# Unread TensorE products in chosen gaps, seven PSUM banks instead of eight, and a new order of steps

**Profile.** One profiled execution on the slowest core, in us unless ns is written; L12 is line 12 of the kernel. 1 busy time (PEld: TensorE's weight loads), 2 busy tenths in 40 slices (PEclk: granted clock), 3 DMA queues, 4 the chain that ended last, 5 costly groups with the idle time before them and its releaser, 6 DMA issues.

```text
span 275.7 us, 6972 instructions; the slowest of 8 cores (268.7 to 275.7 us)
## 1 busy us (share of the span) xinstructions
PE 230.0 (83%) x2607; PEld 179.3 (65%) x2607; DVE 201.2 (73%) x446; ACT 177.2 (64%) x523; POOL 124.8 (45%) x142
## 2 busy tenths in 40 slices
PE   0299668898987899987979998679898899599995
...
DVE  5798699855999945677696365989955599975553
...
PEclk9999779999999999996665699979999999979999
...
GB/s 140 180 274 22 106 0 2 2 2 0 0 2 83 36 2 2 0 4 0 2 0 2 0 4 0 34 26 1 59 2 4 0 2 39 78 0 2 2 4 38
DMA packets 7122, 7.99 MB, mean 29 GB/s; under 512 B 889, under 2 KB 4786, under 8 KB 7090
## 3 DMA queue, kind: packets, MB, share of 16 engines
...
q10 hardware_dynamic: 576, 0.66, 1.1%
...
## 4 chain that ended last, share of the span: by engine, by line
PE 41%; POOL 22%; DVE 16%; ACT 9%; issue 8%; DMA 3%; POOLq 0%; SPq 0%; ACTq 0%; DVEq 0%
POOL sums L968 10%; PE bank L1492 6%; ACT probs L1090 4%; PE bank L1689 4%; PE bank L1640 4%; PE bank L1539 4%; POOL parts L980 3%; PE bank L1557 3%; PE bank L1589 3%; PE bank L1753 3%; DMA x_sb<-in_L_attn_x_dram 3%; PE bank L1608 2%; PE bank L1524 2%; POOL parts L974 2%; PE bank L1727 2%
## 5 line engine op out<-in xcount | busy, mean ns | idle before, releaser
L960 POOL TENSOR_TENSOR rstd<-rstd,neg_half 128x2 f32<-128x2 f32 x14 | 10.1, 724 | 120.5 <-DVE rstd L1346 120.5
L968 POOL TENSOR_TENSOR sums<-sums,neg_half 128x8 f32<-128x8 f32 x32 | 55.8, 1743 | 2.7
L1090 ACT ACTIVATE probs<-bank,neg_max 128x128 f32<-128x128 f32 x128 | 45.5, 395 | 2.3 <-DVE neg_max L1282 2.3
L1390 DVE TENSOR_TENSOR parts<-bank,rope 128x1024 f32<-128x1024 f32 x32 | 38.5, 1213 | 0.0
L1753 PE MATMUL bank<-ident,parts 128*128 128x128 f32 x128 | 22.0, 301 | 11.0 <-POOL parts L980 7.1
L1090 ACT ACTIVATION_READ_ACCUMULATOR probs<-bank,neg_max 128x1 f32 x128 | 30.1, 235 | 0.0
L1753 PEld LDWEIGHTS bank<-ident,parts 128*128 128x128 f32 x128 | 15.5, 153 | 16.3 <-issue 10.2
L1156 ACT ACTIVATE squares<-bank 128x512 f32<-128x512 f32 x32 | 18.6, 610 | 10.8 <-PE bank L1492 10.4
L1282 DVE TENSOR_REDUCE neg_max<-bank 128x4 f32<-128x512 f32 x32 | 21.0, 685 | 5.8 <-PE bank L1557 5.7
L1492 PE MATMUL bank<-wqkv_hi,h_hi 128*128 128x512 f32 x48 | 21.4, 447 | 3.1 <-ACT h_hi L1139 2.9
L1589 PE MATMUL bank<-ident,probs 128*128 128x128 f32 x128 | 20.8, 294 | 2.9 <-ACT probs L1090 2.8
...
## 6 DMA issues: line engine op xcount, KB each, us to landing
...
```

The lines of the kernel that those rows point to most:

```text
L968: nc.gpsimd.tensor_tensor(sums[:, u], sums[:, u], neg_half[:], ALU.pow).then_inc(sems["norms_ready"], 1)
L1090: last = nc.scalar.activation(probs[:, u, row], bank[:, P * n:P * (n + 1)], ACT.Exp, bias=neg_max[:, u, row:row + 1], accum_out=prob_sum[: ...
L1390: nc.vector.tensor_tensor(parts[:, u].rearrange("p o (h d) -> p o h d", d=LOCAL_D), bank[:].rearrange("p (o h d) -> p o h d", o=1, d=LOCAL ...
```

**Starting point.**

- median of 3 runs: 277.37 us (275.61 to 291.14)
- the profiled execution: 277.66 us
- its span on the slowest core (core 7): 275.7 us
- spans of the cores: 268.7 to 275.7 us
- mean granted TensorE clock of the cores: 0.926 to 0.956
- PE busy on core 7: 230.0 us (83%), 2607 products
- DVE, ACT, POOL busy on core 7: 201.2, 177.2, 124.8 us

**Task.**

```python
def reference(x, ...):                       # x: 16 x 256 x 128, f32
    x = x + 0.5 * local_ffn(layernorm(x))
    x = x + full_attention(layernorm(x))
    x = x + 0.5 * local_ffn(layernorm(x))
    return x

def local_ffn(x):                            # two layers, the same weights both times
    for l in range(2):
        q, k, v = split(shift_token(x) @ wqkv[l], 3)     # 8 heads of 64
        q, k = l2norm(q) * qs[l], l2norm(k) * ks[l]
        q, k = rotary_xpos(q, k)
        x = x + local_attention(q, k, v, window=64) @ wo[l]
        h = layernorm(shift_token(x)) * lg[l] + lb[l]
        a, g = split(h @ w1[l] + b1[l], 2)               # 341 columns each
        x = x + (a * gelu(g)) @ w2[l] + b2[l]
    return x

def full_attention(x):                       # causal, 16 heads of 8
    q, k, v = x @ Wq + bq, x @ Wk + bk, x @ Wv + bv
    s = where(causal, q @ k.T / sqrt(8), -inf)
    return (softmax(s) @ v) @ Wo + bo
```

**Change tried.** It has five parts. One: the kernel's own results use 7 PSUM banks; the eighth is `unread`, into which 82 bf16 products of a zero 128x128 and a zero 128x512 are written at chosen places of PE's list, and which nobody reads. An entry `UNREAD.0.0.0.0.14` stands for 14 of them just before the next step. Of the 82, 19 stand ahead of the first three steps, 23 from the end of phase 4 through phase 5, and 14 around `STATE.0.6`; the last one is in phase 8. Two: both sequences of x go first, one on the queue of SyncE and one on that of ScalarE; the weights of q and v go on SyncE's, those of k on ScalarE's. Three: clearing of buffers for later phases is a step `CLEAR` of VectorE's list instead of a part of its start, and GpSimd's pads and full masks are separate steps. Four: the local mask is half as large, and the identity in bf16 is made by ScalarE. Five: all engines' lists are in a new order.

```diff
-BANKS = 8
+BANKS = 7
...
 PE_TEXT = """
-STATE.1.0.0.0.0 STATE.0.0.0.0.1 Q.1.0.3.0.0 COLS.0.0.0.0.2 Q.1.0.0.0.3 Q.1.0.2.0.2 Q.1.0.1.0.1 FOLD.0.0.0.0.4
...
+UNREAD.0.0.0.0.14 STATE.1.0.0.0.0 UNREAD.0.0.0.0.3 STATE.0.0.0.0.1 UNREAD.0.0.0.0.2 Q.1.0.0.0.0 Q.1.0.2.0.1 Q.1.0.1.0.2
...
+S.1.5.2.0.132 UNREAD.0.0.0.0.4 S.1.5.0.0.6542 LNT.0.4.1.0.1 VALF.1.4.0.0.0 UNREAD.0.0.0.0.4 S.1.5.1.0.5306 QF.0.4.1.0.2
+QF.0.4.3.0.1 QF.0.4.0.0.5 QF.0.4.2.0.0 VALF.0.4.0.0.3 MT.1.5.1.1.6 MT.1.5.0.1.4 UNREAD.0.0.0.0.5 E.1.5.0.0.36
+UNREAD.0.0.0.0.2 S.0.5.1.0.2051 E.1.5.1.0.34 UNREAD.0.0.0.0.1 E.1.5.2.0.60 UNREAD.0.0.0.0.1 S.0.5.2.0.4235 E.1.5.3.0.1
...
 SP_TEXT = """
-LOAD.0.0.0.0.0 LOAD.0.0.1.0.0 LOAD.0.0.2.0.0 LOAD.0.0.5.0.0 LOAD.0.0.7.0.0 LOAD.0.0.8.0.0 LOAD.0.0.11.0.0 LOAD.0.0.9.0.0
+LOAD.0.0.0.0.0 LOAD.0.0.2.0.0 LOAD.0.0.4.0.0 LOAD.0.0.5.0.0 LOAD.0.0.7.0.0 LOAD.0.0.8.0.0 LOAD.0.0.11.0.0 LOAD.0.0.9.0.0
...
+        zeros = sb("zeros", [P, 512], BF16)
...
         banks = [psum(f"bank{n}") for n in range(BANKS)]
+        unread = psum("unread")
...
-                nc.gpsimd.memset(ident_b[:], 0.0)
-                nc.gpsimd.memset(mask_local[:], 0.0).then_inc(cleared, 1)
+                general, first = mask_local[:, 1:2], mask_local[:, 0:1]
+                nc.gpsimd.memset(general, 0.0).then_inc(cleared, 1)
...
-            for m in (1, 2):
-                cols = slice(INNER * m, INNER * (m + 1))
-                act.dma_start(raw_qkv[:, 0, cols], a["L0_ffn_wqkv"][0, :, cols]).then_inc(entry_loaded[m], 16)
+            act.dma_start(x_sb[1][:], x_dram[1]).then_inc(x_loaded[1], 16)
+            cols = slice(INNER, 2 * INNER)
+            act.dma_start(raw_qkv[:, 0, cols], a["L0_ffn_wqkv"][0, :, cols]).then_inc(entry_loaded[1], 16)
...
-            act.wait_ge(cleared, 1)
+            act.wait_ge(cleared, 2)
+            nc.scalar.activation(ident_b[:], ident[:], ACT.Copy)
...
+            def clear():
+
+                nc.vector.memset(val_full[:], 0.0).then_inc(zeroed, 1)
+                nc.vector.memset(spaced[:], 0.0)
...
+            nc.vector.memset(zeros[:], 0.0).then_inc(zeros_set, 1)
...
-            pe.wait_ge(cleared, 2)
+            pe.wait_ge(zeros_set, 1)
             for step, part in PE_ORDER:
+                for _ in range(UNREAD.get((step, part), 0)):
+                    nc.tensor.matmul(unread[:], zeros[:, 0:P], zeros[:], start=True, stop=True)
+                if (step, part) == PE_ORDER[0]:
+                    pe.wait_ge(cleared, 2)
```

More of the change, by code:

```diff
@@ L136 @@
     "MT": (DVE, PE, DVE), "Y": (ACTE,), "VAL": (PE, ACTE), "VALF": (PE, ACTE), "R": (PE, ACTE),
-    "QF": (PE, ACTE, DVE), "T": (PE, ACTE), "COLS": (PE, DVE), "FOLD": (PE, DVE), "MASKS": (POOL,), "S": (PE,), "E": (PE,)}
+    "QF": (PE, ACTE, DVE), "T": (PE, ACTE), "COLS": (PE, DVE), "FOLD": (PE, DVE), "MASKS": (POOL,), "CLEAR": (DVE,), "S": (PE,), "E": (PE,)}
 SQUARE, PRODUCT, SUMS, ADDS, NORMS, SCALING = 1, 2, 3, 4, 5, 6
 PE_TEXT = """
-STATE.1.0.0.0.0 STATE.0.0.0.0.1 Q.1.0.3.0.0 COLS.0.0.0.0.2 Q.1.0.0.0.3 Q.1.0.2.0.2 Q.1.0.1.0.1 FOLD.0.0.0.0.4
@@ new lines @@
+VAL.1.0.1.0.3 VAL.0.0.0.0.4 Q.1.0.3.0.5 Q.0.0.3.0.6 COLS.0.0.0.0.0 VAL.1.0.0.0.4 Q.0.0.0.0.1 Q.0.0.2.0.3 VAL.0.0.1.0.0
+FOLD.0.0.1.0.4 FOLD.0.0.0.0.0 Q.0.0.1.0.2 R.1.0.0.0.5 FOLD.0.0.2.0.4 UNREAD.0.0.0.0.2 R.1.0.1.0.6 UNREAD.0.0.0.0.2
+R.1.0.2.0.1 S.1.1.0.0.56 UNREAD.0.0.0.0.6 R.1.0.3.0.3 UNREAD.0.0.0.0.1 T.1.1.0.0.6 S.1.1.1.0.31 R.0.0.2.0.2 T.1.1.1.0.5
+V.1.1.0.0.2 R.0.0.1.0.5 T.1.1.2.0.1 V.1.1.0.2.0 T.1.1.3.0.3 R.0.0.3.0.1 R.0.0.0.0.5 V.1.1.1.0.3 S.0.1.1.0.15 V.1.1.1.2.0
+S.0.1.0.0.62 WO.1.2.0.0.3 T.0.1.2.0.4 LNH.1.2.0.0.3 T.0.1.3.0.1 T.0.1.0.0.2 V.0.1.1.0.4 LNT.1.2.0.0.3 T.0.1.1.0.6
@@ new lines @@
+V.0.1.1.2.0 W1.1.2.0.0.1 V.0.1.0.0.6 W1.1.2.1.0.4 W1.1.2.2.0.2 V.0.1.0.2.0 W2.1.2.0.0.1 WO.0.2.0.0.6 Q.1.2.0.0.1
+LNH.0.2.0.0.6 Q.1.2.3.0.2 Q.1.2.1.0.4 VAL.1.2.1.0.3 Q.1.2.2.0.5 LNT.0.2.0.0.6 VAL.1.2.0.0.1 W1.0.2.0.0.4 W1.0.2.1.0.1
+W1.0.2.2.0.6 UNREAD.0.0.0.0.2 W2.0.2.0.0.1 R.1.2.0.0.6 Q.0.2.0.0.1 R.1.2.1.0.4 Q.0.2.1.0.2 Q.0.2.3.0.0 VAL.0.2.1.0.5
+VAL.0.2.0.0.3 Q.0.2.2.0.4 R.1.2.3.0.1 R.1.2.2.0.3 S.1.3.0.0.65 S.1.3.1.0.13 UNREAD.0.0.0.0.5 T.1.3.0.0.5
+UNREAD.0.0.0.0.2 R.0.2.0.0.0 T.1.3.1.0.6 T.1.3.2.0.3 R.0.2.1.0.5 V.1.3.0.0.2 S.0.3.0.0.5 R.0.2.3.0.4 T.1.3.3.0.1
@@ new lines @@
+V.0.5.1.2.0 V.0.5.0.2.0 V.0.5.2.0.3 V.0.5.3.0.5 V.0.5.2.2.0 Q.1.6.2.0.0 V.0.5.3.2.0 Q.1.6.0.0.6 OT.0.6.0.0.5 Q.1.6.1.0.3
+WOF.0.6.0.0.5 Q.1.6.3.0.2 VAL.1.6.0.0.0 VAL.1.6.1.0.5 UNREAD.0.0.0.0.11 STATE.0.6.0.0.0 UNREAD.0.0.0.0.3 R.1.6.0.0.0
+Q.0.6.0.0.2 Q.0.6.1.0.3 VAL.0.6.0.0.6 R.1.6.1.0.0 Q.0.6.2.0.5 R.1.6.2.0.1 S.1.7.0.0.40 R.1.6.3.0.1 Q.0.6.3.0.2
+VAL.0.6.1.0.6 S.1.7.1.0.31 UNREAD.0.0.0.0.1 T.1.7.0.0.0 UNREAD.0.0.0.0.3 R.0.6.1.0.4 T.1.7.1.0.5 T.1.7.2.0.1 R.0.6.0.0.0
+V.1.7.0.0.4 S.0.7.0.0.50 T.1.7.3.0.3 R.0.6.2.0.6 V.1.7.1.0.1 R.0.6.3.0.3 V.1.7.0.2.0 V.1.7.1.2.0 S.0.7.1.0.63
@@ new lines @@
+WO.1.8.0.0.1 LNH.1.8.0.0.1 T.0.7.0.0.3 T.0.7.2.0.0 T.0.7.1.0.4 T.0.7.3.0.6 V.0.7.0.0.3 LNT.1.8.0.0.1 V.0.7.1.0.0
+V.0.7.0.2.0 W1.1.8.1.0.1 W1.1.8.2.0.6 V.0.7.1.2.0 W1.1.8.0.0.4 WO.0.8.0.0.1 W2.1.8.0.0.4 LNH.0.8.0.0.1 Q.1.8.0.0.4
+VAL.1.8.0.0.6 Q.1.8.2.0.0 Q.1.8.1.0.1 LNT.0.8.0.0.6 W1.0.8.0.0.4 Q.1.8.3.0.6 R.1.8.0.0.3 W1.0.8.2.0.5 W1.0.8.1.0.4
+VAL.1.8.1.0.1 R.1.8.1.0.0 UNREAD.0.0.0.0.1 S.1.9.0.0.50 W2.0.8.0.0.4 R.1.8.3.0.4 Q.0.8.1.0.0 Q.0.8.2.0.6 Q.0.8.0.0.3
+VAL.0.8.1.0.2 Q.0.8.3.0.1 R.1.8.2.0.0 T.1.9.0.0.2 VAL.0.8.0.0.4 S.1.9.1.0.3 T.1.9.1.0.5 V.1.9.0.0.6 R.0.8.1.0.5
@@ L173 @@
+R.0.8.0.0.4 T.1.9.2.0.3 V.1.9.0.2.0 S.0.9.0.0.54 R.0.8.2.0.2 T.1.9.3.0.0 V.1.9.1.0.2 R.0.8.3.0.0 T.0.9.1.0.5 V.1.9.1.2.0
+S.0.9.1.0.30 T.0.9.0.0.4 WO.1.10.0.0.5 V.0.9.0.0.4 LNH.1.10.0.0.5 T.0.9.2.0.0 T.0.9.3.0.3 V.0.9.1.0.0 V.0.9.0.2.0
+LNT.1.10.0.0.5 V.0.9.1.2.0 WO.0.10.0.0.4 W1.1.10.0.0.5 LNH.0.10.0.0.4 W1.1.10.1.0.0 W1.1.10.2.0.3 W2.1.10.0.0.2
+LNT.0.10.0.0.4 W1.0.10.0.0.3 W1.0.10.1.0.4 W1.0.10.2.0.0 W2.0.10.0.0.3
 """
 ACT_TEXT = """
[L175 removed]
@@ new lines @@
+Q.0.0.2.1.0 VAL.0.0.1.1.0 READY.0.0.17.0.0 READY.0.0.10.0.0 READY.0.0.14.0.0 READY.0.0.7.0.0 READY.0.0.18.0.0
+READY.0.0.12.0.0 R.1.0.0.1.0 R.1.0.1.1.0 READY.0.0.8.0.0 Q.0.0.1.1.0 TABLE.0.0.0.0.1 X.1.1.0.1.0 R.1.0.3.1.0 R.1.0.2.1.0
+X.1.1.1.1.0 T.1.1.0.1.0 R.0.0.2.1.0 T.1.1.1.1.0 X.1.1.2.1.0 X.1.1.3.1.0 T.1.1.2.1.0 R.0.0.1.1.0 T.1.1.3.1.0 R.0.0.3.1.0
+R.0.0.0.1.0 V.1.1.0.3.0 READY.0.0.21.0.0 V.1.1.1.3.0 X.0.1.2.1.0 X.0.1.3.1.0 X.0.1.0.1.0 T.0.1.2.1.0 T.0.1.3.1.0
+X.0.1.1.1.0 LNT.1.2.0.1.0 T.0.1.0.1.0 T.0.1.1.1.0 V.0.1.1.3.0 TABLE.0.0.0.0.2 W1.1.2.0.1.0 W1.1.2.1.1.0 W1.1.2.2.1.0
@@ new lines @@
+V.0.1.0.3.0 SPLIT.1.2.0.0.0 Q.1.2.0.1.0 Q.1.2.3.1.0 Q.1.2.1.1.0 Q.1.2.2.1.0 LNT.0.2.0.1.0 VAL.1.2.0.1.0 W1.0.2.0.1.0
+W1.0.2.1.1.0 W1.0.2.2.1.0 SPLIT.0.2.0.0.0 Q.0.2.0.1.0 R.1.2.0.1.0 VAL.1.2.1.1.0 Q.0.2.1.1.0 R.1.2.1.1.0 Q.0.2.3.1.0
+VAL.0.2.1.1.0 VAL.0.2.0.1.0 Q.0.2.2.1.0 R.1.2.3.1.0 R.1.2.2.1.0 TABLE.0.0.0.0.1 X.1.3.0.1.0 X.1.3.1.1.0 X.1.3.2.1.0
+T.1.3.0.1.0 T.1.3.1.1.0 R.0.2.0.1.0 R.0.2.1.1.0 X.1.3.3.1.0 T.1.3.2.1.0 R.0.2.3.1.0 T.1.3.3.1.0 R.0.2.2.1.0 X.0.3.1.1.0
+V.1.3.0.3.0 X.0.3.0.1.0 V.1.3.1.3.0 X.0.3.2.1.0 X.0.3.3.1.0 T.0.3.0.1.0 T.0.3.1.1.0 T.0.3.2.1.0 T.0.3.3.1.0 V.0.3.0.3.0
@@ new lines @@
+V.0.3.1.3.0 LNT.1.4.0.1.0 TABLE.0.0.0.0.2 W1.1.4.0.1.0 W1.1.4.1.1.0 W1.1.4.2.1.0 LNT.0.4.0.1.0 LNT.1.4.1.1.0
+W1.0.4.2.1.0 W1.0.4.1.1.0 W1.0.4.0.1.0 QF.1.4.3.1.0 QF.1.4.0.1.0 QF.1.4.2.1.0 QF.1.4.1.1.0 LNT.0.4.1.1.0 VALF.1.4.0.1.0
+QF.0.4.1.1.0 QF.0.4.0.1.0 QF.0.4.2.1.0 QF.0.4.3.1.0 VALF.0.4.0.1.0 TABLE.0.0.0.0.1 Y.1.5.3.0.0 Y.1.5.0.0.0 Y.1.5.1.0.0
+Y.1.5.4.0.0 Y.1.5.2.0.0 Y.1.5.5.0.0 Y.1.5.9.0.0 V.1.5.0.1.0 Y.1.5.7.0.0 Y.1.5.10.0.0 V.1.5.1.1.0 Y.1.5.6.0.0 Y.1.5.8.0.0
+Y.1.5.11.0.0 V.1.5.3.1.0 V.1.5.2.1.0 Y.0.5.3.0.0 Y.0.5.0.0.0 Y.0.5.9.0.0 OT.1.6.0.1.0 Y.0.5.2.0.0 Y.0.5.1.0.0
@@ new lines @@
+Y.0.5.4.0.0 Y.0.5.5.0.0 Y.0.5.10.0.0 Y.0.5.7.0.0 V.0.5.0.1.0 Y.0.5.6.0.0 V.0.5.1.1.0 Y.0.5.8.0.0 Y.0.5.11.0.0
+STATE.1.6.0.1.0 V.0.5.2.1.0 SPLIT.1.6.0.0.0 V.0.5.3.1.0 Q.1.6.2.1.0 OT.0.6.0.1.0 Q.1.6.0.1.0 VAL.1.6.0.1.0 Q.1.6.1.1.0
+Q.1.6.3.1.0 STATE.0.6.0.1.0 SPLIT.0.6.0.0.0 Q.0.6.0.1.0 R.1.6.0.1.0 VAL.1.6.1.1.0 Q.0.6.1.1.0 R.1.6.1.1.0 VAL.0.6.0.1.0
+R.1.6.2.1.0 Q.0.6.2.1.0 R.1.6.3.1.0 Q.0.6.3.1.0 X.1.7.0.1.0 X.1.7.1.1.0 X.1.7.2.1.0 T.1.7.0.1.0 R.0.6.1.1.0 T.1.7.1.1.0
+R.0.6.0.1.0 X.1.7.3.1.0 VAL.0.6.1.1.0 T.1.7.2.1.0 T.1.7.3.1.0 X.0.7.1.1.0 R.0.6.2.1.0 R.0.6.3.1.0 V.1.7.0.3.0
@@ new lines @@
+V.1.7.1.3.0 X.0.7.0.1.0 X.0.7.2.1.0 X.0.7.3.1.0 T.0.7.0.1.0 T.0.7.1.1.0 T.0.7.2.1.0 T.0.7.3.1.0 LNT.1.8.0.1.0
+TABLE.0.0.0.0.2 W1.1.8.1.1.0 V.0.7.0.3.0 V.0.7.1.3.0 W1.1.8.2.1.0 W1.1.8.0.1.0 SPLIT.1.8.0.0.0 Q.1.8.0.1.0 VAL.1.8.0.1.0
+LNT.0.8.0.1.0 Q.1.8.1.1.0 W1.0.8.0.1.0 Q.1.8.2.1.0 W1.0.8.2.1.0 Q.1.8.3.1.0 R.1.8.0.1.0 R.1.8.1.1.0 W1.0.8.1.1.0
+TABLE.0.0.0.0.1 X.1.9.0.1.0 SPLIT.0.8.0.0.0 Q.0.8.1.1.0 VAL.1.8.1.1.0 Q.0.8.2.1.0 Q.0.8.0.1.0 VAL.0.8.1.1.0 R.1.8.3.1.0
+R.1.8.2.1.0 X.1.9.1.1.0 T.1.9.0.1.0 VAL.0.8.0.1.0 Q.0.8.3.1.0 T.1.9.1.1.0 X.1.9.2.1.0 R.0.8.1.1.0 R.0.8.0.1.0
@@ new lines @@
```

(38 more changed lines are left out.)

177 lines of the change are left out of this document (45 added, 132 removed).

**Estimate beforehand.** The prediction took TensorE at a lowered clock (0.50) in the full attention as the bound. It summed 277.4 - 6 (full attention) - 3 (shorter falls, slowest core) - 1 (entry) = 267.4 us, and forecast 267.5 us, range 260 to 274.

**After the run.** Change in run time: -5.2%.

| | before | after |
|---|---|---|
| median of 4 runs | 277.49 us (275.61 to 291.14) | 267.53 us (262.29 to 273.39) |
| ratio, with its 95% interval | | 0.948 (0.939 to 0.957) |
| the profiled execution | 277.66 us | 262.63 us |
| its span on the slowest core | 275.7 us | 260.8 us |
| spans of the cores, their mean | 268.7 to 275.7, 272.6 us | 257.8 to 260.8, 259.4 us |

The kernel became 5.2% faster by the ratio, which leaves out the two runs of 272.43 and 273.39 us, in which two cores of one die stood at a mean clock of 0.88 to 0.89 and ended some 10 us after the others; the other two took 262.29 and 262.63 us.

The account below looks back on a forecast made before the run.

Parts of the forecast that it names:

- The full attention is bound by TensorE at half clock, and the products end that: Full attention: PE always busy at clock 0.50 in 128 to 136 and 140 to 156 us; full products fill earlier gaps.
- PE is the bound almost without a break from 127.8 us: Full attention, core 7: the chain of waits from 127.79 us runs on PE almost without a break.
- The stage's own 32-row products might let the clock fall in spite of the additions: Phase five: narrow 32-row products remain, so the clock falls all the same; part of the 284 us case.
- 9 us back, 3 us for products in the way, 6 net: Full attention, core 7: 9 us back before DVE limits, less 3 us for products in PE's way, 6 us net.
- The new order has no term: Engines' lists: the new order of steps, like the missing bank, was given no term in the sum.
- 3 us from the shorter falls for the slowest core: Clock falls around 28 to 40 and 178 to 186 us, and core 4 against core 7: another 3 us.
- 1 us from the entry: Kernel's start: earlier x and less work ahead of the first products on POOL give about 1 us.
- The way to the other side, 284 us by 82 products in the way and seven banks: Whole kernel: clock still falls, 82 products (some 19 us of PE) and seven banks delay: about 284 us; slower, chance 0.06.

**Why the prediction was right, and where its steps were not.**

The forecast was 267.5 us, 260 to 274, by 6 us from the full attention, 3 us from shorter falls of the clock, and 1 us from the entry. Measured: 267.53 us over all four runs, 262.29 and 262.63 us in the two that the ratio compares, 0.948 (0.939 to 0.957) of the kernel before. That 267.53 meets the forecast is luck: as the median of four runs it is the mean of 262.63 and 272.43 us, and no run took it. Against the two compared runs the forecast was 5 us too cautious.

**The main cause is the granted clock of TensorE (PE), which 82 unread full-array products (128x128 by 512 columns) hold at its upper level.** With these products left out and all else of the change kept, the kernel took 273.65 to 279.26 us (median 278.7), against 275.94 to 278.32 us in six of seven runs of the kernel before: the gain was all but gone, and the clock was 0.50 again in the middle of the full attention, with PE busy for 4.00 of 4 us. With 23 of the products, those of the end of phase 4 and of phase 5, it took 267.3 us, at a clock of 1.00 in that stage.

- *The full attention is bound by TensorE at half clock, and the products end that: right.* 0.50 is the lower of the two levels (1.2 and 2.4 GHz). On the slowest core of before, PE stood idle for 1.4 us out of 4 (124 to 128 us), and the clock fell to 0.50; it was 0.93 from 136 to 140 us, fell again, and was back for good near 157 us. Afterwards all eight cores show 1.00 there, and the dense products that were 226 ns apart are 122 ns apart. The Trainium skill, "TensorE: Matmul & The Clock Gate", section "What's actually happening", has the array's clock at half or full rate by how busy PE was lately. The traces agree on the two levels, 0.50 and 1.00. On busy time they differ, and the measurement decides: added products of 32 rows by 32 columns kept PE busy for 4.00 of 4 us, and the clock fell.
- *PE is the bound almost without a break from 127.8 us: a little too strong.* The chain that ended last on the slowest core left PE from 136.13 to 139.86 us, for ScalarE and VectorE, 3.7 us. The rest of that stretch was PE's.
- *The stage's own 32-row products might let the clock fall in spite of the additions: this did not happen, and the additions' shape decided it.* The same 82 products, as long but 32 rows by 32 columns, left the clock falling to 0.50 with PE busy for 4.00 of 4 us, and the kernel at 277.7 us. The same page of the Trainium skill, section "Architectural detail: the array is 16× 32×32, not 1× 128×128", divides the array into sixteen blocks of 32 by 32; by that division a product of this form works in one of them. The traces show only that this form does not hold the clock and the full one does, with operands of zeros in both.
- *9 us back, 3 us for products in the way, 6 net: nearly right as a sum.* From the update of stream 1 at the end of phase 4 to stream 0's update after the full attention the kernel without any unread product needs 57.3 us in the mean of the cores, and the changed one 50.2: 7.1 us net. In the chain that ended last on the slowest core unread products stand for 2.5 us of this stretch. But from 110 to 165 us on core 0 PE waited 5.9 us for other engines without the products and 0.6 us with them, and 23 products at 0.22 us are 5.1 us: they mostly took the place of waits, and what they cost net, and so each of the two terms, is not shown.
- *The new order has no term: this is the step that failed.* In the same stretch the kernel before needed 61.0 us, and the changed one without the products 57.3: 3.7 us by the order (with the seven banks and the rest of the change). Of this, 4.9 us are the end of the stage, from stream 1's update to stream 0's, which takes 14.5 us in the old order and 9.6 us in the new one, with the 23 or 82 products and without; in the new order three steps of stream 1's next phase come only behind it. Up to there it lost 1.1 us, and behind the stage 1.4 us, part of that on two cores whose clock stood at 0.81 to the end. So alone it brings 1.4 us in the mean of the cores' spans over the runs (271.4 to 270.0) and hid in the total. It also goes with what the products are worth: 23 of them in the old order, with eight banks, held the clock at 1.00 from 128 us through the full attention too and gave 0.9% (274.65 us, ratio 0.991), and the stretch took 57.6 us. Products alone 3.4 us, order alone 3.7 us, both together 10.9 us. A part of that surplus may be the place of the products, which in the old order waited for a bank that VectorE had to empty; it was not measured.
- *3 us from the shorter falls for the slowest core: about right.* The 59 products outside of phases 4 and 5 bring 3.5 us in the mean of the cores, and 4.8 us in the kernel's time. The slowest core was 3.1 us above the mean span and is 1.4 above it now, as all cores take 50.2 us for the stage, where they had taken 59.9 to 63.7.
- *1 us from the entry: too much.* x's statistics start 2.7 us earlier on the slowest core, but with the transfers put back alone the start of the full-attention stage moved by only 0.4 us (111.3 to 111.7). The first products wait for more than x, and in the changed kernel they run at the lower clock until some 17.4 us on the slowest core, in spite of 19 unread ones ahead of them, where the kernel before showed 1.00 from 8 to 22 us.
- *The way to the other side, 284 us by 82 products in the way and seven banks: it did not come*; with seven banks and no unread product the mean of the spans was 1.4 us below that of the kernel before.
